# A two-layer transformer on one core: a table for the first-pass slots of causal attention, two sets of stage semaphores, and ones rows by DMA

**Profiler page.** How to read it: one execution, slowest core, us unless ns; L and a number is a source line. 1 busy time by engine, 2 the same in 40 slices (tenths; PEclk the granted TensorE clock), 3 DMA queues, 4 the chain that set the end, 5 groups by cost and what they waited for, 6 DMA issues and landing times. The chain is left out here.

```text
span 4231.3 us, 60343 instructions
## 1 busy us (share of the span) xinstructions
PE 3778.0 (89%) x19732; PEld 1808.6 (43%) x19732; DVE 2843.5 (67%) x7049; ACT 2050.9 (48%) x3685; POOL 919.6 (22%) x804
## 2 busy tenths in 40 slices
PE   7899977899988989898969999688999799899988
PEld 6233334233334555555542333342333355555555
DVE  3889856789856653565349897658897566436643
ACT  2366652266655651465123666423666466415641
POOL 1201013201014322332240010141010233223322
PEclk7799988799998999999987999897999899999999
DMA  3322002211010000000032220022220200100000
GB/s 77 48 31 32 1 3 42 41 23 27 14 42 22 6 26 31 22 6 6 20 71 31 31 32 1 2 50 33 31 32 2 61 8 1 52 20 13 1 11 25
DMA packets 129553, 108.89 MB, mean 26 GB/s; under 512 B 40872, under 2 KB 122320, under 8 KB 128208
## 3 DMA queue, kind: packets, MB, share of 16 engines
q1 hardware_dynamic: 129232, 104.92, 12.3%
HBM read 41.15 MB, written 4.19 MB: 11 GB/s over the span
## 5 line engine op out<-in xcount | busy, mean ns | idle before, releaser
L722 ACT ACTIVATE probs<-banks 128x1024 f32<-128x1024 f32 (+3 forms) x1280 | 1081.4, 895 | 756.1 <-PE banks L690 753.4
L761 DVE TENSOR_REDUCE chunk_max<-banks 128x1 f32<-128x512 f32 (+2 forms) x1728 | 1102.5, 684 | 73.3 <-PE banks L648 54.4
L648 PE MATMUL banks<-stack_k,stack_q 96*128 96x512 bf16 (+3 forms) x2560 | 825.2, 376 | 80.8 <-PEq L142 44.4
L690 PE MATMUL banks<-stack_q,stack_k 99*128 99x512 bf16 (+3 forms) x2560 | 662.0, 350 | 18.6 <-ACT probs L722 18.6
L667 PE MATMUL banks<-probs,values 128*17 128x512 f32 (+3 forms) x5120 | 591.9, 534 | 20.4 <-ACT probs L722 17.0
L648 PEld LDWEIGHTS banks<-stack_k,stack_q 96*128 96x128 bf16 x2560 | 241.4, 99 | 727.4 <-DVE chunk_max L761 402.4
L615 POOL TENSOR_SCALAR_AFFINE_SELECT probs<-probs 128x512 f32<-128x512 f32 x256 | 162.7, 636 | 1670.6 <-ACT probs L722 1667.4
L1321 ACT ACTIVATE probs_l<-probs_l,nmax 128x256 f32<-128x256 f32 x512 | 255.9, 500 | 342.2 <-DVE nmax L1444 340.7
L1198 PE MATMUL banks<-wqkv,hT 128*128 128x512 f32 x768 | 359.7, 606 | 2.6 <-issue 2.6
L690 PEld LDWEIGHTS banks<-stack_q,stack_k 99*128 99x128 bf16 x2560 | 232.5, 99 | 279.5 <-ACT probs L722 100.5
L1613 PE MATMUL banks<-hnT,w 128*128 128x512 f32 x704 | 315.4, 609 | 3.5 <-ACT hnT L1636 3.5
(11 more groups left out here) (189 smaller groups left out, 4933.5 us busy)
## 6 DMA issues: line engine op xcount, KB each, us to landing
stack_q<-parts SPq DMA_DIRECT2D x384, 64.0 KB, 2.4
stack_k<-parts SPq DMA_DIRECT2D x384, 64.0 KB, 2.4
xpos<-in_c_xpos SPq DMA_DIRECT2D x4, 2048.0 KB, 8.3
wqkv<-in_L_ffn_wqkv SPq DMA_DIRECT2D x12, 512.0 KB, 12.6
w<-in_L_ffn_w SPq DMA_DIRECT2D x16, 320.0 KB, 3.3
x_tok<-in_L_attn_x SPq DMA_DIRECT2D x8, 512.0 KB, 6.0
rope<-in_c_rope SPq DMA_DIRECT2D x2, 2048.0 KB, 7.5
hs_f<-x_mid SPq DMA_DIRECT2D x16, 256.0 KB
```

Of the source, the lines that this page charges most:

```text
L648: ins = pe.matmul(out, sq[0:KS, c, j0 + j, i * P:(i + 1) * P], sk[0:KS, cc, j0 + j, 0:width], start=True, stop=not (diag and heads > 1), s ...
L690: ins = pe.matmul(ps[:, SCORE + j, off:CH], keys, sq[0:KS + PARTS, c, j, off:CH], start=True, stop=True, skip_group_check=True)
L722: act.activation(probs[:, s % 2, 2 * half:2 * half + 2, off:CH], ps[:, SCORE + 2 * half:SCORE + 2 * half + 2, off:CH], ACT.Exp)\
L761: dve.tensor_reduce(chunk_max[:, n % 2, j:j + heads, i, cc], bank[:, 0:heads * width].rearrange("p (h n) -> p h n", h=heads), AX.X, ALU.ma ...
```

**Old kernel.**

- time before, median of 3: 4228.54 us (4228.1 to 4229.81)
- the profiled execution's own time: 4233.28 us
- its span: 4231.3 us
- PE busy: 3778.0 us, 89%
- DVE busy: 2843.5 us, 67%
- ACT busy: 2050.9 us, 48%
- POOL busy: 919.6 us, 22%
- mean granted TensorE clock: 0.933 of full speed

**Task.**

```python
def attention(x, Wq, Wk, Wv, Wo):            # 16 heads of 16; the second one has latent projections and rope
    q, k, v = heads(x @ Wq), heads(x @ Wk), heads(x @ Wv)
    dot = einsum('bhqd,bhkd->bhqk', q, k) * scale
    dot = where(tril(ones((t, t))), dot, -inf)
    return merge(softmax(dot) @ v) @ Wo

x = L0_attn_x                                              # (2, 2048, 256)
x = layernorm(x + attention_0(x))
x = layernorm(x + linear_mxfp4(x))
x = layernorm(x + attention_1(x))
x = layernorm(x + local_transformer(x))                    # 2 layers: window attention, gated feed-forward
```

**Change tried.** Three things change. (1) The number of slots in front of `attend` and in each step comes from a fixed table, 24 in front, instead of from a formula; order and work of the slots stay. (2) Stage semaphores come from two sets in turn, and the weight semaphores exist once for each layer, so that a stage's end clears its set without the second barrier; only the last feed-forward stage of a batch item keeps it. (3) The rows of ones of the second key stack are copied by DMA from those of the first, instead of the memset; and the second group's stack is loaded in two halves, behind items 1 and 2, as for group 2, not whole behind item 0.

```diff
 TURN_LAG = 2
-ROWS_LAG = 4
-RATE = 1.1
+FIRST_PASS_SHARE = (
+    24,
+    5, 8, 4, 9, 5, 5, 9, 11, 5, 3, 2, 3, 6, 5, 5, 5, 6, 7, 7, 6,
+    5, 2, 3, 3, 3, 5, 4, 4, 5, 4, 5, 4, 6, 3, 5, 2, 5, 1, 4, 2,
...
+    2, 3, 2, 2, 3, 0, 3, 0, 5, 1, 0, 0, 1,
+)

@@ def first_pass_slots():
     slots.append((len(ITEMS) - 1, "maxima"))
-    fixed = 128
-    cost = [fixed + (CH if what == "maxima" or what[3] < ITEMS[n][1] else what[1] * (what[2] + 1) * P)
-            for n, what in slots]
-    work = [GH * (fixed + CH - max(0, kt - TPC * c) * P) for n, g, c, kt in STEPS]
-    slots_to, work_to = np.cumsum(cost), np.concatenate([[0], np.cumsum(work)])
-    due = {}
-    for n in range(len(ITEMS)):
-        first = next(s for s, step in enumerate(STEPS) if step[0] == n)
-        due[max(0, first - ROWS_LAG)] = slots.index((n, "maxima")) + 1
     plan, taken = [], 0
     for s in range(len(STEPS) + 1):
-        need = max([slots_to[m - 1] - RATE * (work_to[d] - work_to[s]) for d, m in due.items() if d >= s] + [0])
-        upto = len(slots) if s == len(STEPS) else max(taken, int(np.searchsorted(slots_to, need)) + (need > 0))
+        upto = taken + FIRST_PASS_SHARE[s] if s < len(FIRST_PASS_SHARE) else len(slots)

@@ class Stage:
-        while len(pool) < len(names):
-            pool.append(nc.alloc_semaphore(f"stage_sem{len(pool)}"))
-        self.by_name = dict(zip(names, pool))
+        own = pool["sets"][pool["next"]]
+        while len(own) < len(names):
+            own.append(nc.alloc_semaphore(f"stage_sem{pool['next']}_{len(own)}"))
+        self.by_name = dict(zip(names, own))
+        pool["next"] = 1 - pool["next"]

-    def end(self, also=()):
+    def end(self, also=(), barrier=False):
         for s in [*self.by_name.values(), *also]:
             self.nc.sync.sem_clear(s)
-        self.nc.all_engine_barrier()
+        if barrier:
+            self.nc.all_engine_barrier()

@@ def program(nc, a, out):
-    pool = []
+    pool = dict(sets=([], []), next=0)
...
-    k["ahead"] = {name: nc.alloc_semaphore(f"ahead_{name}") for name in LOCAL_AHEAD + FFN_AHEAD}
+    k["ahead"] = [{name: nc.alloc_semaphore(f"ahead_{name}_{l}") for name in LOCAL_AHEAD + FFN_AHEAD}
+                  for l in range(DEPTH)]

@@ def attend(...), sync
                 sp.dma_start(wo[:, :, :], wo_in.rearrange("(t p) n -> p t n", p=P)).then_inc(S["w_in"], 16)
+                sp.dma_start(stacks[1][1][KS:KS + PARTS, :, :, :], stacks[0][1][KS:KS + PARTS, :, :, :])\
+                    .then_inc(S["ones_rows"], 16)
...
-                    items = (0,) if g % 2 or not g else (1, 2)
+                    items = (0,) if g % 2 else (1, 2)

@@ def attend(...), gpsimd
-                pool.memset(stacks[1][1][KS:KS + PARTS, :, :, :], 1.0).then_inc(S["ones_rows"], 1)
-                pool.wait_ge(S["ones_rows"], 1)

@@ def attend(...), tensor
-                            pe.wait_ge(S["ones_rows"], 1)
+                            pe.wait_ge(S["ones_rows"], 16)

@@ def feed_forward(...)
-    S.end([early[name] for name in FFN_AHEAD])
+    S.end([early[name] for name in FFN_AHEAD], barrier=last)
```

More of the change, by code:

```diff
@@ L842, in _ @@
                 def _(pool):
-                    build_tables(k, pool)
+                    build_tables(k, pool, 0)
             @block.tensor
@@ L1049, in load_local_weights @@
 def load_local_weights(k, eng, l):
-    a, W, ahead = k["a"], k["local"], k["ahead"]
+    a, W, ahead = k["a"], k["local"], k["ahead"][l]
     eng.dma_start(W["tab"][:, :, :, :], a["c_xpos"]).then_inc(ahead["tables"], 16)
@@ L1063, in load_local_weights, with build_tables @@
     eng.dma_start(W["wo"][:, :, :], a["L1_ffn_wo"][l].rearrange("(t p) n -> p t n", p=P)).then_inc(ahead["w_o"], 16)
-def build_tables(k, pool):
-    W, ahead = k["local"], k["ahead"]
+def build_tables(k, pool, l):
+    W, ahead = k["local"], k["ahead"][l]
     pool.wait_ge(ahead["tables"], 16)
@@ L1087, in zero_ffn_padding @@
 def zero_ffn_padding(k, pool, F):
-    done = k["ahead"]["w_zero"]
+    done = k["ahead"][0]["w_zero"]
     pool.memset(F["w1"][:, :, 2 * FULL:2 * FULL + P], 0.0).then_inc(done, 1)
@@ L1095, in load_ffn_weights @@
 def load_ffn_weights(k, eng, l, F):
-    nc, a, ahead = k["nc"], k["a"], k["ahead"]
+    nc, a, ahead = k["nc"], k["a"], k["ahead"][l]
     row = lambda w: w[l:l + 1, :]
@@ L1139, in local_attention @@
     nc, a, ps, x, identf = k["nc"], k["a"], k["ps"], k["x"], k["identf"]
-    W, early = k["local"], k["ahead"]
+    W, early = k["local"], k["ahead"][l]
     S = Stage(nc, k["pool"], "kept masks zero_x halves zero_k h_T h_T_out qk_q qk_k v_mm v_out "
@@ L1500, in feed_forward @@
     last = l == DEPTH - 1
-    early = k["ahead"]
+    early = k["ahead"][l]
     BT, BA, BG, BY = 0, 2, 4, 6
@@ L1583, in emit @@
                     if c == 1 and not last:
-                        build_tables(k, pool)
+                        build_tables(k, pool, l + 1)
                     if last and not ahead:
```

**Estimate beforehand.** It took VectorE to bound attend's first 20 steps almost as much as the front. From 4228.5 us it took 22 (rows of ones), 24 (slots) and 34 (barriers), giving 4148 us, 8 times in 10 between 4115 and 4182.

**Outcome.** The kernel now needs 2.8% less time.

The changed kernel takes 4110.01 us (median; 4107.33 to 4110.97), the kernel before 4229.16 us in the same comparison: a ratio of 0.9715, 95% interval 0.9702 to 0.9728, so 119 us less.

A forecast was written before the change was run, and what follows sets the result against it.

The forecast's parts named there:

- The table: In attend, 43 of about 67 front slots go into the steps; 6 us won per attention, 24 us in all.
- real slack comes only after 476 us: In attend, VectorE is busy 45.9 of 50 us behind the front; its slack, 36.9 of 50, comes only later.
- The second barriers: At stage ends, some 500 semaphore clears of 0.06 to 0.08 us leave the path: 30 to 38 us, say 34.
- The rows of ones: In attend's front, DMA removes the memset that delays the cast and first reductions: 4 x 5.5 = 22 us.
- The fear of late rows: In attend, late maxima and crowded steps stall each of 64 items 1.5 us beyond what is won: about 4245 us.
- The second half of the fear: In attend's steps, 5 to 11 slots in a step hold back score matmuls; part of the 96 us stall.

**Why the forecast missed, and what made the kernel faster.**

The kernel is 119 us faster, and the forecast had 80: 24 us for the first-pass slots dealt by the table, 34 for the second barriers, 22 for the GpSimd memset of the rows of ones. Each part was run by itself, and measured 46.1, 45.3 and 24.9 us. The two largest single causes are the missing second barriers (45 us) and, inside the table, the even deal of slots behind the front (37 us). A slot is one bank of scores on TensorE and one reduction on VectorE, by which the row maxima are found ahead; an attention has 160 steps in 16 items.

**The table: 24 us forecast, 46.1 measured alone. This is the step that failed.** The forecast read the table by its first entry, 24 slots in front, and asked only how much of the shorter front (the slots ahead of step 0) survives. That question it answered about right: with the table alone step 0 starts 26.8 us sooner, but step 20 only 5 us sooner, against the 6 us forecast for each attention, since VectorE bounds the first 20 steps in either kernel (busy 45.9 of 50 us before, 49.6 after). What it put at nothing, without a reason, was the new deal behind step 24, on which it said only that VectorE has slack late. With the table in front and the formula's deal put back behind step 24 the kernel took 4146.8 us, 37 us more than the changed kernel; with the formula's 68 slots put back in front and the table left behind it took 4123.4 us, 13 us more. **So the largest cause of the gain in `attend` is the even deal behind step 24, about 37 us, and the front about 13.**

The mechanism: a slot costs more in one kind of step than in another. By kind of step from step 24 on, worked out from the traces of the two kernels, mean of the four attentions (a full step works on all 512 queries; the diagonal steps are the last four of an item and shorter; slots include the transposes of maxima and outputs; idle is time in which the trace has no matmul running):

| steps | how many | slots before, after | us before, after | TensorE idle before, after |
|---|---|---|---|---|
| full, from an item's third on | 64 | 284, 231 | 190.0, 177.1 | 0.9, 0.2 |
| full, an item's first two | 20 | 66, 85 | 57.0, 60.0 | 4.4, 3.4 |
| diagonal | 52 | 86, 120 | 110.3, 111.2 | 10.0, 5.5 |

The table takes 53 slots out of the 64 full steps, which become 12.9 us shorter, 0.24 us for each slot, and puts 53 more into the others, which become only 3.9 us longer. That is 9 us for each attention, 36 in all. With the table in front and the formula's deal put back behind step 24, the 64 full steps take 190.0 us again. In the full steps TensorE is busy without a break, and each slot adds to its work; the mean length of such a step by its number of slots (us) is nearly a straight line:

| slots in the step | 0 | 1 | 2 | 3 | 4 | 5 | 6 |
|---|---|---|---|---|---|---|---|
| before | - | - | - | - | 2.89 | 3.07 | - |
| after | 2.03 | 2.17 | 2.42 | 2.62 | 2.82 | 3.07 | 3.39 |

VectorE is not what makes them long in the changed kernel: it is busy for 150.9 of their 177.1 us. At the ends of items TensorE has pauses of its own, and there a slot fills idle time. The formula left four and more steps without a slot at several ends and dealt 4 and 5 to the steps ahead. In the steps 124 to 131 of the kernel before TensorE is busy for all of 23.33 us, in the four diagonal steps behind them for 6.34 of 7.32; VectorE is busy for 21.84 and 1.71 us (busy us and instructions of PE, PEld, DVE, ACT, POOL; PEclk; DMA share; GB/s):

```profile
3241.67:3265.00 23.33, 23.33 (x138) 7.27 (x137) 21.84 (x45) 15.51 (x16) 0.00 (x0) 1.00 0.00 1
3265.00:3272.32 7.32, 6.34 (x49) 1.64 (x48) 1.71 (x6) 5.10 (x8) 2.46 (x4) 1.00 0.01 2
```

The forecast said that real slack comes only after 476 us, and read this from windows of 50 us, which hold some 19 steps each and average these runs and holes. It was not so even in the windows: VectorE is idle for 11 us in the one that begins at 276 us, where a run of steps without a slot lies:

```profile
276.00:326.00 50.00, 48.71 (x329) 16.58 (x329) 38.67 (x80) 33.55 (x42) 4.44 (x7) 1.00 0.43 64
```

Of the 77 us in which VectorE is idle behind step 24 of each attention before, 44 lie in the diagonal steps and 22 in the first two steps of items, and only 12 in the 64 full ones.

**The second barriers: 34 us forecast, 45.3 measured alone.** This term was too small as well, by two things. With the two sets of semaphores alone the gaps between stages shrink by 39.0 us, or 0.08 us for each of some 500 clears, where the forecast took 34 out of its 30 to 38. And stages become shorter themselves: `project_out` (the projection behind the attention) falls from 114.9 to 109.8 us over its four runs, `project` from 303.1 to 299.7, `feed_forward` from 554.5 to 552.3. The forecast had nothing for that; in `project_out` it goes with TensorE's clock, whose granted share over the first 5.8 us of each run is 0.71 there, where it was 0.50 to 0.56 before. The first 5.1 us of the first `project_out`, in the kernel before and in the changed kernel (busy us and instructions of PE, PEld, DVE, ACT, POOL; PEclk; DMA share; GB/s):

```profile
597.60:602.70 5.10, 5.10 (x17) 4.19 (x18) 0.42 (x1) 1.49 (x4) 0.00 (x0) 0.51 0.02 5
```

```profile
574.70:579.80 5.10, 5.07 (x29) 4.23 (x30) 2.26 (x7) 2.04 (x6) 0.00 (x0) 1.00 0.02 5
```

The granted clock is 0.51, nearly all of it at the lower level of 1.2 GHz, behind a pause of 3.9 us, and 1.00, the level of 2.4 GHz, behind one of 1.1 us; 29 matmuls run in the time of 17. The fourth `project_out` of the changed kernel has 1.00 too; the second and third, behind pauses as short, have 0.71 over their first 5.8 us, since the clock falls for 3.4 us after they have begun. The Trainium skill ("TensorE: Matmul & The Clock Gate", Part 1: The HAM clock gate) says that a gate sets the clock by how busy the engine has lately been; the two stretches shown agree. The forecast priced a pause by its length alone.

**The rows of ones: 22 us forecast, 24.9 measured alone, right.** Without the memset of 6.92 us on GpSimd VectorE's cast takes 0.16 us, not 5.97, in each attention, and step 0 starts 5.9 us sooner, so the full length comes back: VectorE bounds the front. The Trainium skill ("GPSIMD Engine Reference", 8. Key points) says that the two engines share an SBUF interface and contend when VectorE runs in a two-port mode or has two inputs in SBUF. The trace agrees as far as it goes: the cast is held until the memset ends at 133.3 us, while VectorE's own memset of 128x384 beside it takes 0.38 us with it and without. In which mode the cast ran no row shows.

**The fear of late rows was unfounded.** The forecast's strongest way to a slower kernel was that maxima land too late for their item's first scores, and that 5 to 11 slots in a step hold the scores back. After the change TensorE's matmuls wait 5.5 us in all for them, in 8 places, and its weight loads 12.0 us, in 19 (waiter, releaser, us in total, times, longest):

```profile
PEld banks L693 <- DMA stack_q<-max_rows: 12.0, 19, 1.7
PE banks L693 <- DMA stack_q<-max_rows: 5.5, 8, 1.5
```

The second half of the fear came true in part: the first 20 steps take 76 to 79 us instead of 55.5. That is less than the 32.7 us by which step 0 starts sooner with all three parts, so it eats most of the shorter front and no more.

How much of the remaining 3 us between the sum of the parts (116.3) and the whole (119.2) is more than chance was not tried; the parts' intervals are wider than that. Nor was the loading of the second group's stack in two halves run apart from the table.

**What to carry to other kernels.**

Where a side task is dealt over the steps of a main loop, ask for each kind of step what one more piece adds to its length: here 0.24 us in the steps in which TensorE never stood still, and 0.07 us in the others, so moving pieces was worth more than a shorter prologue, which a bound engine mostly gave back within 24 steps. Look for slack at the grain of one step, and on the engine that sets the step's length; windows of many steps average bursts and holes away. A pause at a stage's start cost its length and, where TensorE's clock fell in it, the half-speed stretch behind it.

**What the runs showed of the hardware that was not expected.**

Identical stages of one execution differ by 7 us, and the clock differs with them. In the changed kernel the second `attend` takes 453.9 us and the fourth 447.2, by the same instructions. The windows that lie 22 to 32 and 32 to 42 us behind the start of each, the second `attend` first, and one more of the second (columns as above):

```profile
767.40:777.40 10.00, 7.51 (x52) 2.51 (x52) 9.83 (x23) 1.85 (x4) 1.71 (x3) 1.00 0.01 3
777.40:787.60 10.20, 9.61 (x41) 3.82 (x42) 6.73 (x15) 4.68 (x5) 0.00 (x0) 0.50 0.62 93
849.10:855.90 6.80, 6.74 (x29) 3.03 (x30) 2.66 (x5) 3.85 (x5) 0.00 (x0) 0.50 0.00 0
...
2797.80:2807.80 10.00, 7.51 (x50) 2.35 (x50) 9.72 (x23) 1.85 (x4) 1.77 (x3) 0.99 0.01 3
2807.80:2818.00 10.20, 9.65 (x59) 3.54 (x56) 10.16 (x23) 6.34 (x7) 0.00 (x0) 1.00 0.65 96
```

In the second `attend` the clock had come up and fell back to 0.50 for 10.2 us, and later for 6.8 us more; the fourth has one such stretch of 3.4 us, at 2825.3 us. Ahead of the first fall TensorE kept pausing for VectorE, for 1.78 us at the longest, but it did so in the fourth as well, where the clock stayed up: both are busy for 7.51 of 10 us. Why it falls in one and not in the other stays open. In the kernel before no `attend` has such a second fall, and the four lie within 0.2 us of each other. The kernel with the formula's 68 slots in front and the table behind has a late fall in its first `attend`, which takes 456.7 us where the other three take 451.5 to 451.7.
